# Expert stage of a mixture-of-experts kernel: padding rows indexed beyond the bounds check of the row scatter, in place of spare rows

## The chip, the core and the metric

One core of one Trainium2 chip runs the whole program. The metric is the device time of one execution in microseconds; of the kernel before, three runs gave 1060.15, 1060.57 and 1061.70, median 1060.57.

## What is computed

An audio tower of three parts on 8 sequences of 8192 tokens with 128 features, all in float32. Tokens are pooled by 16 with a softmax over each chunk, which leaves 8 x 512 = 4096 rows. A gated attention block with convolutions follows. The last part is a mixture of experts, and it is what the change touches:

```python
logits = x @ Wr                                   # 64 experts
probs = softmax(logits); top_w, top_i = top_k(probs, 6)
top_w = top_w / sum(top_w)
routed = sum over e of swiglu(x, Wg[e], Wu[e], Wd[e]) * gate[:, e]
out = shared + routed + x
```

Each of the 4096 rows goes to six of 64 experts, so there are 24,576 pairs of a row and an expert.

## The kernel before, in words

**Stages.** Pooling (`pool_chunks`), attention and routing (`attend_and_route`), the plan of the expert blocks (`plan`), the experts (`experts`) and the sum of the six outputs of each row (`combine`) run one after the other, each but the plan in a block of its own; engines are ordered by semaphores that the code writes out by hand. The order of the attention steps is a written list (`ORDER`, line 403).

**Dispatch.** While a sequence's routing is being worked out, POOL scatters its normalised rows by indirect DMA into the DRAM table `xs` (line 965, 192 scatters of 128 rows). A row there holds 146 numbers: 128 features, six expert numbers, six places and six weights. A place is the number of the row of the DRAM table `ys` that will take the output of this row and expert; places start at `PLACE0` (line 277) and are made by an iota (line 554). Each expert owns a region of `xs`; behind its last row 128 rows of zeros with -1 in the last 18 columns are written (line 390), so that a block which is only partly filled reads rows that no expert claims.

**Plan.** Experts' regions are cut into blocks of 128 rows. There are always 256 blocks (`BLOCKS`, line 275), enough for any routing. A block holds rows of one expert; the last block of an expert is filled up with padding rows, and blocks beyond the last expert carry the expert number 64 and hold padding alone.

**Experts.** 256 blocks go in 64 groups of four (`GR`), as a software pipeline of three stages with two buffers. SP loads a group's rows (line 1257). PE turns them (1280), multiplies with gate and up weights (1292), turns the hidden rows (1303) and multiplies with the down weights (1311); ACT copies and applies silu (1322, 1328); DVE multiplies (1340), copies (1378) and scales the output by its weight into `e_out` (1387). DVE also finds for every row its place and weight among the six, by comparing the six expert numbers with the block's (1351, 1356, 1362). A padding row matches none, so its place comes out as 0. For such rows line 1365 computes a spare row, from the table `nowhere` (made once by POOL, line 320: block x 128 + partition), and line 1373 adds it, which gives the index `e_dest`. The spare rows are the first 256 x 128 rows of `ys`, which nobody reads. POOL scatters each block's 128 output rows of 512 B to `ys` (line 1267), one indirect DMA a block, four a group, 256 in all. POOL waits for `e_out` and `e_dest` of the group; DVE may write `e_dest` and `e_out` of a group only when the scatters of two groups earlier have landed (lines 1372 and 1386). At the end POOL waits for all of them (line 1272), and the stage's block ends.

**Combine.** SP and ACT load `ys` from `PLACE0` on (lines 1425, 1448), DVE and PE add the six rows of a token (1442, 1458 to 1464), and SP stores the result (1431).

Of the kernel before, what the change touches and what calls it, by code (L numbers as in the profile page):

```python
# [18 lines left out]
ALU = mybir.AluOpType  # L19
# [254 lines left out]
REGION = N + P  # L274
BLOCKS = -(-(-(-(N * K + NE * (P - 1)) // P)) // 4) * 4
ROW = D + 3 * K
PLACE0 = BLOCKS * P


def plan(nc, mem, sem, ctx, xs, psP):  # L280

    base, ident, iota = mem["base"], mem["ident"], mem["iota"]
    tile_e, tile_row, tile_eb, nowhere = (mem[n] for n in ("tile_e", "tile_row", "tile_eb", "nowhere"))
    HB = BLOCKS // P
    def sb(name, shape, dt=F32):
        return ctx.enter_context(nc.sbuf_tensor(name, shape, dt))

    region = sb("p_region", [P, NE])
    cnt = sb("p_count", [P, NE])
    cnti = sb("p_count_int", [P, NE], I32)
    msk = sb("p_masked_int", [P, NE], I32)
    padded = sb("p_padded", [P, NE])
    ends, starts, shift = sb("p_ends", [P, NE]), sb("p_starts", [P, NE]), sb("p_shift", [P, NE])
    zero_e = sb("p_zero_e", [P, NE])
    first = sb("p_first", [P, HB])
    cmp = sb("p_cmp", [P, HB, NE])
    te, tr, valid, sh = (sb("p_" + n, [P, HB]) for n in ("te", "tr", "valid", "sh"))  # L300
    tails = sb("p_tails", [1, NE], I32)
    ZP = 32
    zeros = sb("p_zeros", [ZP, P // ZP, ROW])
    teb = sb("p_te_bcast", [P, HB, P])
    er = sb("p_te_row", [1, BLOCKS])
    pk = sb("p_packed", [1, BLOCKS // 4])
    made, chain, turned, tails_ok, tailed = (sem("p_made"), sem("p_step"), sem("p_turned"), sem("p_tails_ok"),
                                             sem("p_tailed"))
    cols = sem("p_cols_ok")
    spread = sem("p_spread")  # L310

    def on_pool(pool):
        nc.gpsimd.iota(region[:, :], [[REGION, NE]], base=1, channel_multiplier=0,
                       allow_small_or_imprecise_dtypes=True).then_inc(made, 1)
        nc.gpsimd.iota(first[:, :], [[P * P, HB]], base=0, channel_multiplier=P,
                       allow_small_or_imprecise_dtypes=True).then_inc(made, 1)
        nc.gpsimd.memset(zero_e[:, :], 0.0).then_inc(made, 1)
        nc.gpsimd.memset(zeros[:, :, 0:D], 0.0).then_inc(made, 1)
        nc.gpsimd.memset(zeros[:, :, D:ROW], -1.0).then_inc(made, 1)
        nc.gpsimd.iota(nowhere[:, :], [[P, BLOCKS]], base=0, channel_multiplier=1,  # L320
                       allow_small_or_imprecise_dtypes=True).then_inc(made, 1)

    def on_dve(dve):
        n = [0]

        def step(ins):

            n[0] += 1
            ins.then_inc(chain, 1)
            dve.wait_ge(chain, n[0])  # L330

        dve.wait_ge(made, 6)
        nc.vector.tensor_scalar(tails[0:1, :], base[0:1, :], -1.0, None, ALU.add).then_inc(tails_ok, 1)
        step(nc.vector.tensor_tensor(cnt[:, :], base[:, :], region[:, :], ALU.subtract))
        step(nc.vector.tensor_scalar(cnt[:, :], cnt[:, :], float(P - 1), None, ALU.add))
        step(nc.vector.tensor_copy(cnti[:, :], cnt[:, :]))
        step(nc.vector.tensor_scalar(msk[:, :], cnti[:, :], -P, None, ALU.bitwise_and))
        step(nc.vector.tensor_copy(padded[:, :], msk[:, :]))
        step(nc.vector.tensor_tensor_scan(ends[:, :], padded[:, :], zero_e[:, :], 0.0, ALU.add, ALU.add))
        step(nc.vector.tensor_tensor(starts[:, :], ends[:, :], padded[:, :], ALU.subtract))  # L340
        step(nc.vector.scalar_tensor_tensor(out=shift[:, :], in0=starts[:, :], scalar=1.0, in1=region[:, :],
                                            op0=ALU.add, op1=ALU.subtract))

        f3 = first[:, :].unsqueeze(2).to_broadcast([P, HB, NE])
        step(nc.vector.tensor_tensor(cmp[:, :, :], ends[:, :].unsqueeze(1).to_broadcast([P, HB, NE]), f3,
                                     ALU.is_le))
        step(nc.vector.tensor_reduce(te[:, :], cmp[:, :, :], AX.X, ALU.add))
        step(nc.vector.tensor_copy(teb[:, :, :], te[:, :].unsqueeze(2).to_broadcast([P, HB, P])))

        step(nc.vector.tensor_scalar(valid[:, :], te[:, :], float(NE), None, ALU.is_lt))  # L350
        step(nc.vector.tensor_scalar(te[:, :], te[:, :], float(NE - 1), None, ALU.min))
        step(nc.vector.tensor_tensor(cmp[:, :, :], iota[:, :].unsqueeze(1).to_broadcast([P, HB, NE]),
                                     te[:, :].unsqueeze(2).to_broadcast([P, HB, NE]), ALU.is_equal))
        step(nc.vector.tensor_tensor(cmp[:, :, :], cmp[:, :, :],
                                     shift[:, :].unsqueeze(1).to_broadcast([P, HB, NE]), ALU.mult))
        step(nc.vector.tensor_reduce(sh[:, :], cmp[:, :, :], AX.X, ALU.add))
        step(nc.vector.tensor_tensor(tr[:, :], first[:, :], sh[:, :], ALU.subtract))
        nc.vector.tensor_tensor(tr[:, :], tr[:, :], valid[:, :], ALU.mult).then_inc(cols, 1)
        dve.wait_ge(turned, 1)

        nc.vector.tensor_copy(tile_eb[:, :], psP[:, 0:BLOCKS]).then_inc(spread, 1)
        step(nc.vector.tensor_scalar(er[0:1, :], psP[0:1, 0:BLOCKS], float(NE - 1), None, ALU.min))
        e4 = er[0:1, :].rearrange("o (g n) -> o g n", n=4)
        step(nc.vector.tensor_copy(pk[0:1, :], e4[:, :, 3]))
        for m in (2, 1, 0):
            step(nc.vector.scalar_tensor_tensor(out=pk[0:1, :], in0=pk[0:1, :], scalar=float(NE), in1=e4[:, :, m],
                                                op0=ALU.mult, op1=ALU.add))
        nc.vector.tensor_copy(tile_e[0:1, :], pk[0:1, :])
        step(nc.vector.tensor_copy(tile_row[0:1, :], psP[0:1, BLOCKS:2 * BLOCKS]))
        dve.wait_ge(spread, 1)  # L370

    def on_pe(pe):
        pe.wait_ge(cols, 1)
        for h in range(HB):

            nc.tensor.matmul(psP[:, h * P:(h + 1) * P], teb[:, h, :], ident[:, :], start=True, stop=True)
        for h in range(HB):
            mm = nc.tensor.matmul(psP[0:1, BLOCKS + h * P:BLOCKS + (h + 1) * P], tr[:, h:h + 1],
                                  ident[:, :], start=True, stop=True)
        mm.then_inc(turned, 1)  # L380

    def clear_tails(eng, engine, first):

        eng.wait_ge(tails_ok, 1)
        eng.wait_ge(made, 6)
        with eng.Fori(0, NE // 2 // 4) as t:
            rows = nc.values_load_multi_w_load_instructions(
                tails[0:1, bass.ds(t * 4 + first, 4)], engines=(engine,), min_val=0, max_val=NE * REGION - P)[1]
            for row in rows:
                eng.dma_start(xs[bass.ds(row, P), :].rearrange("(z r) f -> z (r f)", z=ZP),  # L390
                              zeros[:, :, :].rearrange("z r f -> z (r f)")).then_inc(tailed, 16)

    def on_sp(sp):
        clear_tails(sp, mybir.EngineType.SP, 0)
        sp.wait_ge(tailed, 16 * NE)

    def on_act(act):
        clear_tails(act, mybir.EngineType.Activation, NE // 2)

    return on_pool, on_dve, on_pe, on_sp, on_act  # L400


# [770 lines left out]
def experts(nc, mem, sem, xs, ys):  # L1173
# [1 line left out]


    gu, down, ident, tile_e, tile_row = (mem[n] for n in ("gu", "down", "ident", "tile_e", "tile_row"))
    tile_eb, nowhere = mem["tile_eb"], mem["nowhere"]
    GR = 4
    NG = BLOCKS // GR  # L1180
    with ExitStack() as ctx:
# [79 lines left out]
        def _(pool):  # L1261
            def store(g, q):
# [3 lines left out]
                for n in range(GR):  # L1266
                    pool.indirect_dma_start(  # L1267
                        out=ys, out_offset=bass.IndirectOffsetOnAxis(ap=dest[:, q, n:n + 1], axis=0),
                        in_=yb[:, q, n, :], in_offset=None).then_inc(stored[q], 16)
            pipeline(pool, s3b=store)  # L1270
            for q in range(2):
                pool.wait_ge(stored[q], 16 * GR * (NG // 2))
# [62 lines left out]
        def _(dve):  # L1335
# [9 lines left out]
            def find_places(g, q):  # L1345

                def tiles(table):
# [14 lines left out]
                nc.vector.tensor_reduce(found_e[:, q, :, :], at_e[:, :, :, :], AX.X, ALU.add).then_inc(placed, 1)  # L1362

                dve.wait_ge(placed, g + 1)
                nc.vector.scalar_tensor_tensor(out=off[:, q, :], in0=found_e[:, q, :, 0], scalar=0.0, in1=tiles(nowhere),
                                               op0=ALU.is_equal, op1=ALU.mult).then_inc(offed, 1)

            def index_places(g, q):
                dve.wait_ge(offed, g + 1)
# [97 lines left out]
def build(nc, x, tok_wT, par_d, proj_w, out_w, cosT, sinT, wr, shared_gu, shared_d, gu, down, out):  # L1467

    with ExitStack() as ctx:
# [20 lines left out]
        with nc.Block() as block:  # L1490
# [24 lines left out]
            "gu": arena[:, 0:NE * 2 * F],  # L1515
            "down": arena[:, NE * 2 * F:],
            "tile_eb": sb("tile_eb", [P, BLOCKS]),
            "nowhere": sb("nowhere", [P, BLOCKS]),
            "iota": sb("iota", [P, NE]),
            "base": sb("next_row", [P, NE]),  # L1520
            "tile_e": sb("tile_e", [1, BLOCKS // 4], I32),
# [61 lines left out]
```

## Time and profile before

| | |
|---|---|
| median of three runs | 1060.57 us (1060.15 to 1061.70) |
| the profiled execution | 1063.51 us, of which the span from first to last instruction 1061.8 us |
| mean granted TensorE clock | 0.901 of full speed |
| busy | PE 77%, DVE 72%, POOL 70%, ACT 44% |
| expert stage, first to last scatter | 688.93 to 1016.09 us |

Times within the profile count from the start of the span. "Busy" is time inside instructions; what an engine's queue spends between them is given as idle time with what ended it, and "issue" stands for a gap in which the engine waited for nothing that the profile shows. POOL is the engine whose queue issues indirect DMAs; the row of such an instruction is the time in which POOL prepares it, not the transfer.

### The profile page before, as it was taken

How to read it: one execution, taken by the hardware profiler on the slowest of the kernel's cores; microseconds unless marked ns; L12 is line 12 of the kernel's file. 1: busy time of each engine (PE TensorE's matmuls, PEld its weight loads, DVE VectorE, ACT ScalarE, POOL GpSimd, SP SyncE). 2: the span in 40 equal slices, each digit the busy share in tenths (PEclk: the TensorE clock that was granted, in tenths of full speed). 3: DMA queues.
4: the chain of work that ended last, by engine and by line, in shares of the span. 5: the costliest groups of instructions: out<-in, count | busy, mean ns of one | idle time of the engine just before them, and what ended most of it. 6: DMA issues, size and time to landing. Idle time of an engine off the chain costs nothing. (4 is left out here: it accounts for less than half of the span.)

```text
span 1061.8 us, 18748 instructions
## 1 busy us (share of the span) xinstructions
PE 817.1 (77%) x3676; PEld 530.4 (50%) x3677; DVE 765.9 (72%) x2047; ACT 465.4 (44%) x920; POOL 739.5 (70%) x777
## 2 busy tenths in 40 slices
PE   6999999998378977977887640487877777777726
PEld 3555555553244444544454430366666666666515
DVE  3999999999499999999986451255555555555526
ACT  4777777776275746646633320122222222222100
POOL 3999999999232288788877776077777777777720
PEclk9999999999599988988969675699999999999857
DMA  5333343431000011111111777343344343344259
GB/s 206 129 133 143 121 156 119 142 135 40 1 0 1 9 40 46 49 46 43 52 46 54 273 312 192 88 118 111 108 111 114 97 120 108 108 112 110 76 215 356
DMA packets 82357, 117.84 MB, mean 111 GB/s; under 512 B 13840, under 2 KB 51088, under 8 KB 81296
## 3 DMA queue, kind: packets, MB, share of 16 engines
q1 hardware_dynamic: 64272, 77.58, 23.2%
q0 software_dynamic: 14336, 31.16, 8.5%
q10 hardware_dynamic: 3712, 8.69, 2.5%
q8 instruction: 13, 0.21, 0.1%
q14 instruction: 24, 0.20, 0.1%
HBM read 79.36 MB, written 38.01 MB: 111 GB/s over the span
## 5 line engine op out<-in xcount | busy, mean ns | idle before, releaser
L1267 POOL DMA_INDIRECT ys<-e_out,e_dest x256 | 246.2, 962 | 110.5 <-issue 80.1
L965 POOL DMA_INDIRECT xs<-scatter_rows,r_slot_int x192 | 199.6, 1040 | 58.4 <-issue 55.4
L208 POOL TENSOR_TENSOR x_weighted<-x_T,x_exp 128x512 f32<-128x512 f32 x128 | 162.8, 1272 | 27.7 <-ACT x_exp L200 27.7
L1292 PE MATMUL ps_eG<-arena,e_rows_T 128*128 x512 | 131.3, 401 | 27.5 <-issue 23.8
L162 PE MATMUL ps_logit<-x_T,tok_wT_sb 128*128 128x512 f32 x256 | 131.4, 596 | 0.0
L1328 ACT ACTIVATE e_silu<-ps_eG 128x256 f32<-128x256 f32 x128 | 49.2, 384 | 174.9 <-PE ps_eG L1292 174.4
L1292 PEld LDWEIGHTS ps_eG<-arena,e_rows_T 128*128 128x128 f32 x512 | 94.3, 194 | 53.2 <-issue 42.3
L154 PEld LDWEIGHTS ps_xT<-ident,x_in 128*128 128x128 f32 x512 | 64.6, 142 | 75.7 <-issue 75.2
L180 ACT ACTIVATE x_T<-ps_xT 128x512 f32<-128x512 f32 x128 | 76.5, 597 | 52.9 <-PE ps_xT L154 52.9
L170 PE MATMUL ps_logit<-x_max_bias,x_minus 128*128 128x512 f32 x192 | 98.6, 595 | 0.9 <-ACT x_max_bias L187 0.9
L233 DVE TENSOR_REDUCE x_max<-ps_logit 128x32 f32<-128x512 f32 x128 | 87.5, 683 | 13.6 <-PE ps_logit L162 13.5
L1373 DVE TENSOR_TENSOR e_dest<-e_place_weight,e_off 128x4 int32<-128x4 f32 x64 | 10.7, 166 | 115.6 <-DMA ys<-e_out,e_dest 115.6
L259 DVE TENSOR_REDUCE x_wsum<-x_weighted 128x32 f32<-128x512 f32 x128 | 86.2, 674 | 0.0
L1322 ACT ACTIVATE e_rows_T<-ps_eX 128x512 f32<-128x512 f32 x64 | 38.2, 597 | 106.7 <-PE ps_eX L1280 105.8
L154 PE MATMUL ps_xT<-ident,x_in 128*128 128x128 f32 x512 | 77.5, 275 | 9.3 <-DMA x_in<-in_x 9.3
L1303 PE MATMUL ps_eH<-ident,e_hidden 128*128 128x128 f32 x256 | 42.1, 287 | 40.0 <-DVE e_hidden L1340 39.9
L1311 PE MATMUL ps_eY<-arena,e_hidden_T 128*128 x512 | 70.1, 281 | 0.9 <-DVE e_hidden_T L1378 0.9
L1311 PEld LDWEIGHTS ps_eY<-arena,e_hidden_T 128*128 128x128 f32 x512 | 66.7, 195 | 7.8 <-issue 3.8
L213 POOL TENSOR_TENSOR x_exp_halves<-x_exp 128x256 f32<-128x256 f32 x96 | 69.8, 727 | 0.0
L162 PEld LDWEIGHTS ps_logit<-x_T,tok_wT_sb 128*128 128x128 f32 x256 | 46.1, 191 | 45.9 <-issue 42.3
L1280 PE MATMUL ps_eX<-ident,e_rows 128*128 128x128 f32 x256 | 39.4, 278 | 34.8 <-DMA e_rows<-xs 34.8
L200 ACT ACTIVATE x_exp<-ps_logit,par 128x512 f32<-128x512 f32 x96 | 64.9, 677 | 0.0
(206 smaller groups left out, 1622.1 us busy)
## 6 DMA issues: line engine op xcount, KB each, us to landing
x_in<-in_x SPq DMA_DIRECT2D x32, 1024.0 KB, 5.2
e_rows<-xs SPq DMA_DIRECT2D x256, 73.0 KB
arena<-in_gu SPq DMA_DIRECT2D x4, 2048.0 KB, 20.5
arena<-ys SPq DMA_DIRECT2D x8, 768.0 KB, 18.3
arena<-ys ACTq DMA_DIRECT2D x8, 768.0 KB, 19.8
arena<-in_down SPq DMA_DIRECT2D x4, 1024.0 KB, 22.7
ys<-e_out,e_dest POOLq DMA_INDIRECT x256
xs<-scatter_rows,r_slot_int POOLq DMA_INDIRECT x192
```

Of the source, the lines that this page charges most:

```text
L154: mm = nc.tensor.transpose(psX[v % 2][:, a * P:(a + 1) * P], xin[:, n, k, a * D:(a + 1) * D], ident[:, :])
L162: nc.tensor.matmul(psL[v % R][:, :], wT[:, :], xT[:, v, :], start=True, stop=True)\
L170: nc.tensor.matmul(psL[v % R][:, :].rearrange("d (g c) -> d g c", g=GU), minus[:, :], mb[:, v % R, :].unsqueeze(2).to_broadcast([P, GU, CH ...
L180: nc.scalar.activation(xT[:, v, :].rearrange("d (g a q) -> d a g q", g=GU, a=A), psX[v % 2][:, :].rearrange("d (a g q) -> d a g q", a=A, g ...
L208: nc.gpsimd.tensor_tensor(xe[:, v % R, :], xT[:, v, :], ex[:, v % R, :], ALU.mult)\
L213: nc.gpsimd.tensor_tensor(eh[:, v % R], e3[:, :, 0:CHUNK // 2], e3[:, :, CHUNK // 2:], ALU.add)\
L233: nc.vector.tensor_reduce(mx[:, v % 2, :], psL[v % R][:, :].rearrange("d (g c) -> d g c", g=GU), AX.X, ALU.max).then_inc(maxed, 1)
L259: nc.vector.tensor_reduce(wsum[:, n, k, :], src, AX.X, ALU.add).then_inc(wsummed, 1)
L965: nc.gpsimd.indirect_dma_start(out=xs, out_offset=bass.IndirectOffsetOnAxis(ap=sli[:, b % 2, c // K, c % K:c % K + 1], axis=0), in_=rows[: ...
L1267: pool.indirect_dma_start(out=ys, out_offset=bass.IndirectOffsetOnAxis(ap=dest[:, q, n:n + 1], axis=0), in_=yb[:, q, n, :], in_offset=None ...
L1292: mm = nc.tensor.matmul(psG[2 * q + m][:, n * 2 * F:(n + 1) * 2 * F], xT[:, q, (2 * m + n) * P:(2 * m + n + 1) * P], gu[:, bass.ds(es[n] * ...
L1311: mm = nc.tensor.matmul(psY[:, n * P:(n + 1) * P], hTt[:, q, n * P:(n + 1) * P], down[:, bass.ds(es[n] * D, D)], start=True, stop=True)
```

## The change

Padding rows get an index above the bound that the scatter is given (`bounds_check=PLACES`, 24,576; rows with a larger index are left out and raise no error). `PLACE0` becomes 1, so the first real place is row 1 and the table `ys` shrinks from 57,344 to 24,577 rows. The table `nowhere` and its iota go; line 1365 gives 49,152 where the place is 0, and 0 elsewhere.

```diff
-PLACE0 = BLOCKS * P
+PLACE0, PLACES = 1, N * K
...
-        nc.gpsimd.iota(nowhere[:, :], [[P, BLOCKS]], base=0, channel_multiplier=1,
-                       allow_small_or_imprecise_dtypes=True).then_inc(made, 1)
...
-        dve.wait_ge(made, 6)
+        dve.wait_ge(made, 5)
...
-        eng.wait_ge(made, 6)
+        eng.wait_ge(made, 5)
...
                     pool.indirect_dma_start(
                         out=ys, out_offset=bass.IndirectOffsetOnAxis(ap=dest[:, q, n:n + 1], axis=0),
-                        in_=yb[:, q, n, :], in_offset=None).then_inc(stored[q], 16)
+                        in_=yb[:, q, n, :], in_offset=None, bounds_check=PLACES, oob_is_err=False).then_inc(stored[q], 16)
...
-                nc.vector.scalar_tensor_tensor(out=off[:, q, :], in0=found_e[:, q, :, 0], scalar=0.0, in1=tiles(nowhere),
-                                               op0=ALU.is_equal, op1=ALU.mult).then_inc(offed, 1)
+                nc.vector.tensor_scalar(off[:, q, :], found_e[:, q, :, 0], 0.0, float(2 * PLACES), ALU.is_equal, ALU.mult)\
+                  .then_inc(offed, 1)
```

## Rows read from the trace of the kernel before

**Rows 1.** The page's first part: busy us, share of the span, instructions.

```profile
PE 817.1 (77%) x3676; PEld 530.4 (50%) x3677; DVE 765.9 (72%) x2047; ACT 465.4 (44%) x920; POOL 739.5 (70%) x777
```

**Rows 2.** Busy time by stretch, expert stage and combine.

```profile
core 0: us, PE busy (x) PEld busy (x) DVE busy (x) ACT busy (x) POOL busy (x), PEclk, DMA share, GB/s
...
693.99:1008.79 314.80, 245.49 (x1464) 201.41 (x1462) 174.80 (x547) 82.71 (x182) 236.55 (x246) 0.98 0.38 107
1008.79:1016.09 7.30, 0.00 (x0) 0.00 (x0) 0.00 (x0) 0.00 (x0) 5.77 (x6) 0.50 0.16 54
1016.09:1020.52 4.43, 0.00 (x0) 0.00 (x0) 0.00 (x0) 0.00 (x0) 0.00 (x0) 0.50 0.04 15
1020.52:1061.80 41.28, 22.76 (x70) 17.96 (x70) 23.21 (x44) 1.92 (x5) 0.00 (x0) 0.71 0.97 356
```

**Rows 3.** The page's costliest groups: busy us, mean ns, idle us before, releaser.

```profile
L1267 POOL DMA_INDIRECT ys<-e_out,e_dest x256 | 246.2, 962 | 110.5 <-issue 80.1
L965 POOL DMA_INDIRECT xs<-scatter_rows,r_slot_int x192 | 199.6, 1040 | 58.4 <-issue 55.4
```

**Rows 4.** Waits in the stretch 640 to 1040: total us, times, longest us.

```profile
DVE e_dest L1373 <- DMA ys<-e_out,e_dest: 115.6, 62, 3.5
...
POOL ys L1267 <- issue: 80.1, 252, 2.0
...
POOL ys L1267 <- DVE e_out L1387: 30.4, 4, 29.5
```

**Rows 5.** Timeline of POOL: start us, us, instruction, idle before it.

```profile
688.93 0.96 POOL L1267 DMA_INDIRECT ys<-e_out,e_dest  x1 [29.47 <-DVE e_out L1387]
690.19 0.96 POOL L1267 DMA_INDIRECT ys<-e_out,e_dest  x1 [0.30 <-issue]
691.46 0.96 POOL L1267 DMA_INDIRECT ys<-e_out,e_dest  x1 [0.30 <-issue]
692.72 0.96 POOL L1267 DMA_INDIRECT ys<-e_out,e_dest  x1 [0.30 <-issue]
693.99 0.96 POOL L1267 DMA_INDIRECT ys<-e_out,e_dest  x1 [0.31 <-issue]
```

**Rows 6.** Timeline of all engines, end of the expert stage.

```profile
1015.13 0.96 POOL L1267 DMA_INDIRECT ys<-e_out,e_dest  x1 [0.31 <-issue]
1020.52 6.35 SPq L1425 DMA_DIRECT2D arena<-ys  x8
```

**Rows 7.** Timeline of DVE: the expert stage's start, and later.

```profile
687.40 0.69 DVE L1387 TENSOR_TENSOR e_out<-ps_eY,e_place_weight 128x512 f32<-128x512 f32 x1
...
691.56 0.69 DVE L1387 TENSOR_TENSOR e_out<-ps_eY,e_place_weight 128x512 f32<-128x512 f32 x1
...
695.92 0.16 DVE L1373 TENSOR_TENSOR e_dest<-e_place_weight,e_off 128x4 int32<-128x4 f32 x1 [2.08 <-DMA ys<-e_out,e_dest]
...
802.24 0.68 DVE L1387 TENSOR_TENSOR e_out<-ps_eY,e_place_weight 128x512 f32<-128x512 f32 x1
...
807.24 0.68 DVE L1387 TENSOR_TENSOR e_out<-ps_eY,e_place_weight 128x512 f32<-128x512 f32 x1
```

**Rows 8.** Lines 320 and 1365: ns min/median/max, first and last start us.

```profile
L320 POOL IOTA nowhere<- x1: 345/345/345, 280.6 to 280.6; 128x256 f32 x1
...
L1365 DVE SCALAR_TENSOR_TENSOR e_off<-e_place_weight,nowhere x64: 161/164/165, 677.5 to 999.5; 128x4 f32<-128x4 f32 x64
L1365 DVEq ALU_OP  x60: 40/40/40, 698.1 to 999.4; - x60
```

**Rows 9.** Lines 1267 (from 700 us on), 965 and 1090, the same view.

```profile
L1267 POOL DMA_INDIRECT ys<-e_out,e_dest x243: 955/962/994, 699.0 to 1008.8; - x122
...
L965 POOL DMA_INDIRECT xs<-scatter_rows,r_slot_int x192: 957/962/1457, 367.0 to 658.5; - x192
...
L1090 DVE TENSOR_SCALAR ln_var<-ln_mv x8: 169/170/171, 351.9 to 614.8; 128x4 f32<-128x4 f32 x8
```

**Rows 10.** DMA queue of POOL's scatters, 700 to 1000 us: packets, MB, share.

```profile
q0 software_dynamic: 7488, 15.35, 14.6%
```

**Rows 11.** Costliest groups of POOL between 380 and 470 us.

```profile
L965 POOL DMA_INDIRECT xs<-scatter_rows,r_slot_int x56 | 60.4, 1079 | 16.8 <-issue 16.0 <-DVE r_slot_int L1152 0.9
```

More of the change, by code:

```diff
@@ L276 @@
 ROW = D + 3 * K
-PLACE0 = BLOCKS * P
+PLACE0, PLACES = 1, N * K
 def plan(nc, mem, sem, ctx, xs, psP):
     base, ident, iota = mem["base"], mem["ident"], mem["iota"]
-    tile_e, tile_row, tile_eb, nowhere = (mem[n] for n in ("tile_e", "tile_row", "tile_eb", "nowhere"))
+    tile_e, tile_row, tile_eb = (mem[n] for n in ("tile_e", "tile_row", "tile_eb"))
     HB = BLOCKS // P
@@ L1177, in experts @@
     gu, down, ident, tile_e, tile_row = (mem[n] for n in ("gu", "down", "ident", "tile_e", "tile_row"))
-    tile_eb, nowhere = mem["tile_eb"], mem["nowhere"]
+    tile_eb = mem["tile_eb"]
     GR = 4
@@ L1517, in build @@
             "tile_eb": sb("tile_eb", [P, BLOCKS]),
-            "nowhere": sb("nowhere", [P, BLOCKS]),
             "iota": sb("iota", [P, NE]),
```

## The prediction

> **What bounds the kernel now.** I read the page's totals first, then stretches by stage, then the expert stage's groups, its waits and its timeline. The totals show PE, DVE and POOL all at 70 to 77% of the span, so no engine can be named from them [rows 1]. By stage it is plainer: from 693.99 to 1008.79 us POOL is busy 236.55 of 314.80 us and PE 245.49, with DMA at a share of 0.38; then 7.30 us in which only POOL works, 4.43 us in which nothing does, and 41.28 us of combining at a DMA share of 0.97 [rows 2]. The change lies in the middle of this, in the row scatter of line 1267.
>
> That scatter is issued 256 times by POOL, 962 ns busy each [rows 3]. Of the idle time before them 80.1 us in 252 gaps (0.318 us each) is put down to "issue", and 30.4 us to DVE, nearly all of it the 29.47 us before the first group [rows 4, 5]. So one scatter costs 1.27 to 1.28 us of POOL's queue, back to back: the starts 690.19, 691.46, 692.72, 693.99 are 1.27 us apart, and from the first (688.93) to the last (1015.13) there are 255 steps in 326.20 us, 1.279 us each [rows 5, 6]. A group of four takes 5.1 us. DVE's rows show the same from the other side: the output of a group (line 1387) starts at 687.40 and 691.56, 4.16 us apart, while POOL has no backlog; from the third on, DVE waits for the landing of an earlier scatter before it may write the indices (line 1373, 115.6 us in all), and outputs come 5.0 us apart (802.24, 807.24) [rows 4, 7]. **POOL's issue of scatters sets the period, 5.1 us; the rest of the stage could go at 4.16.** DMA bytes don't: share 0.38 [rows 2].
>
> **The change part by part.** The stage scatters 64 groups x 4 blocks x 128 = 32,768 rows, of which 4096 x 6 = 24,576 are real; 8,192 (a quarter, 64 blocks' worth) are padding. Counting the reference's own choice of experts on its inputs, 226 blocks hold a real row, 162 of them no padding, and the last 30 are padding alone.
>
> *Removed.* (1) A 128x256 iota on POOL, 345 ns, once, at 280.6 us in set-up [rows 8]; POOL has its first scatter at 367.0 us [rows 9], so nothing waits on it: 0. (2) A quarter of the scatter's bytes, 8,192 x 512 B = 4.2 MB. The queue that carries them uses 14.6% of the DMA engines [rows 10] and all queues together 0.38 [rows 2], so this is idle time made longer: 0 in mid-stage. (3) At the stage's end the last issue starts at 1015.13, ends at 1016.09, and the combine's first loads are issued at 1020.52 [rows 6]. After another fourth scatter (692.72 + 0.96 = 693.68) the waiting DVE goes on at 695.92, 2.24 us later [rows 5, 7]. That is a landing with data; the last blocks have none afterwards. What such a landing costs is in no row: between 0 and 2.2 us saved, I take the middle, -1 us. The Trainium skill ("DMA: Bandwidth & Descriptors", Anatomy of one DMA) puts most of a DMA's fixed 2 us down to the write receipt of the memory; by it this term would be nearly -2 us. No row here parts receipt from issue.
>
> *Replaced.* Line 1365's scalar_tensor_tensor on 128x4 (median 164 ns, x64) becomes a tensor_scalar on 128x4, for which line 1090's 170 ns stands [rows 8, 9]: +6 ns x 64 = +0.4 us of DVE, in front of the 115.6 us in which DVE waits anyway: 0. Its address arithmetic, 40 ns x 60, goes with it, equally covered. Were the cover gone (POOL faster), the two would be -2 us together. The wait for `made` counts 5 in place of 6: 0.
>
> *Moved.* Places start at row 1 in place of 32,768, so the combine reads from byte 512 on, same lengths and strides: 0, with 1 us either way kept for the stage that is at 0.97 DMA. Queues, order and waits stay.
>
> *Added.* Each of the 256 scatters now compares every index with a bound. **Here the profile has no row**: every indirect DMA before goes without. Its nearest rows are the instruction's own: 955 to 994 ns in the expert stage whatever the engines do beside it, and 957/962/1457 (least, median, most) for the 584-byte rows of line 965 [rows 9]. So bytes don't price it; what the issue is made of (fixed part, part per row) isn't seen. Upward I bound it by the worst of these, +0.495 us x 256 = +127 us; downward by the rest of the stage, which can't follow faster than 4.16 us: (5.1 - 4.16) x 62 = -58 us. I take the row nearest in kind, the same instruction on the same queue at its median: +0.
>
> Sum: 0 + 0 - 1 + 0 + 0 = -1 us. The profiled execution lasted 1063.5 (span 1061.8), so it would be 1062.5; the median of the three runs was 1060.57, and by it the forecast is 1059.6. Anything within 0.2% (2.1 us) can't be told from no change.
>
> **Rivals.**
> *The check makes the issue dearer (slower).* Place: POOL's queue, line 1267, which has no slack, so each added ns counts 256 times. It decides from +8 ns on (2.1 / 256). For: 128 more comparisons on the engine that binds, and a program that must drop rows has to keep its read and write sides alike, which needs work even where no row is dropped. Line 965 shows the same instruction at a mean of 1.040 us over its 192 [rows 3], and 1.079 us over the 56 between 380 and 470 us [rows 11]: it does stretch. At that size, +0.117 x 256 = +30: 1090. At the bound, 1187. Against: the instruction is as long for 146 numbers a row as for 128, so it isn't at a limit that every little thing moves.
>
> *The check is a branch taken row by row (much slower).* If following each row's own decision cost as much again as the whole issue does now, +0.962 x 256 = +246: 1307. For it speaks only that a row left out is a decision per row; against it, that 128 rows are prepared in 0.96 us now, which leaves 7.5 ns for each. The Trainium skill ("GPSIMD Engine Reference", 3.1 Elementwise) states that data-dependent branching costs about 12 cycles an element on this engine; as an estimate by that page, 128 x 12 at its 1.2 GHz would be 1.28 us a scatter and over 300 us in all. No row here shows such a branch.
>
> *Dropped rows cost nothing to issue (faster).* If the 962 ns were all per row, a quarter of it gone would be 0.24 x 256 = -62 us, cut by the 4.16 us floor; half of it per row gives -31: about 1030, anywhere from 1003 to 1057. For: issue time looks like work per row, since it doesn't move with bytes. It would show as uneven durations, the last 30 scatters shortest. Then PE, 245.49 of 314.80 us busy [rows 2], and the chain through DVE are next in line. Against: a check in each row eats some of it.
>
> *The drop doesn't happen* (the bound is not applied, or the rows are still sent elsewhere): the queue moves as much as before, 15.35 MB from 700 to 1000 us [rows 10]; time 1060.6.
>
> **How the numbers follow.** Unchanged issue, 0.40: 1059.6, with 1057.5 to 1062. Dearer, 0.30: 1063 to 1187, most of it under 1105. A branch by row, 0.02: 1307. Cheaper, 0.23: 1003 to 1057. No drop, 0.05: 1060.6. The range takes the middle cases, the upper part of the cheaper one and the lower two thirds of the dearer: 1036 to 1105; the likeliest case's own is 1057.5 to 1062. Faster by over 0.2% (under 1058.4): 0.23 and a fifth of the unchanged case, about 0.31. Slower (over 1062.7): 0.30, 0.02 and a little: 0.33. Same: 0.36.
>
> **What would show it.** Right: line 1267 still x256 at 962 ns with 0.30 gaps, output copies 5.0 us apart, queue 0 fewer bytes by 4.2 MB, combine start after the last issue about 1 us sooner than 4.43. Dearer: a longer mean or gap at line 1267 and a stage longer by 256 times it, while PE and DVE keep their busy times. Cheaper: shorter and uneven durations, DVE's 115.6 us of waits melting. Wrong altogether: a change in the attention stage before 688 us, or in the combine's 41.28 us by over 1 us.

## The result and the profile after

The changed kernel takes **1067.22 us** (median of four runs, 1066.91 to 1067.90) against 1061.06 us before: ratio 1.006, 95% interval 1.0042 to 1.0077. It is slower by 4.5 to 8.2 us. The forecast was 1059.6 us, no change.

Of the changed kernel, the DMA queue that carries POOL's scatters (packets, MB, share), the two groups of scatters on its page, and line 1267's scatter alone (ns min/median/max). The file is two lines shorter there, so line 1267 is now line 1265:

```profile
q0 software_dynamic: 14336, 27.00, 7.5%
...
L1265 POOL DMA_INDIRECT ys<-e_out,e_dest x256 | 250.9, 980 | 109.4 <-issue 72.9
L963 POOL DMA_INDIRECT xs<-scatter_rows,r_slot_int x192 | 199.1, 1037 | 57.8 <-issue 55.7
```

```profile
L1265 POOLq MOVE  x256: 29/29/38, 687.0 to 1013.0; - x128
L1265 POOL DMA_INDIRECT ys<-e_out,e_dest x256: 978/979/1012, 687.8 to 1018.6; - x128
```

Every scatter got longer, from a median of 962 to 979 ns, with hardly any spread: those of the last groups, which carry padding alone, too. The scatters that the change doesn't touch (line 963) did not [rows 3]. The same queue of the kernel before, over the whole program:

```profile
q0 software_dynamic: 14336, 31.16, 8.5%
```

So it moves 4.16 MB less, as the change says, in exactly as many packets. In front of each scatter stands a register move of 29 ns that was not there, which I hadn't foreseen.

From the first scatter to the last, the kernel before and the changed one (columns as in [rows 2]):

```profile
688.93:1015.13 326.20, 250.15 (x1492) 205.50 (x1491) 178.29 (x557) 84.08 (x185) 245.20 (x256) 0.97 0.38 106
...
687.79:1018.58 330.79, 251.29 (x1492) 206.47 (x1490) 179.98 (x557) 84.06 (x185) 249.92 (x255) 0.97 0.34 93
```

There are 330.79 us where there were 326.20: +4.6 us, or 18 ns in each of 255 steps. The first scatter comes 1.1 us earlier than before, which is no effect of the change: a second trace of the kernel before (`move_only` below) has it at 687.9. The combine's first load is issued here:

```profile
1018.58 0.98 POOL L1265 DMA_INDIRECT ys<-e_out,e_dest  x1 [0.30 <-issue]
1023.85 6.35 SPq L1423 DMA_DIRECT2D arena<-ys  x8
```

That is 4.29 us after the last scatter's end, 4.43 before [rows 6], and the combine then takes 41.25 us to the end of the span of 1065.1, 41.28 before [rows 2].

### The profile page after: what moved, and what is told of

Its sections match the earlier page's. It is cut to its first block and busy times, and to the rows that moved or that the text cites. A ratio compares the mean times of both kernels' runs of the same rounds, so it can differ in the third digit from the quotient of the medians.

```text
span 1065.1 us, 18943 instructions
## 1 busy us (share of the span) xinstructions
PE 817.5 (77%) x3676; PEld 530.4 (50%) x3677; DVE 767.4 (72%) x2047; ACT 465.4 (44%) x920; POOL 743.5 (70%) x776
## 3 DMA queue, kind: packets, MB, share of 16 engines
q0 software_dynamic: 14336, 27.00, 7.5%
## 5 line engine op out<-in xcount | busy, mean ns | idle before, releaser
L1265 POOL DMA_INDIRECT ys<-e_out,e_dest x256 | 250.9, 980 | 109.4 <-issue 72.9
L1371 DVE TENSOR_TENSOR e_dest<-e_place_weight,e_off 128x4 int32<-128x4 f32 x64 | 10.7, 167 | 125.6 <-DMA ys<-e_out,e_dest 125.6
```

The costliest lines, as they stand in the source:

```text
L1265: pool.indirect_dma_start(out=ys, out_offset=bass.IndirectOffsetOnAxis(ap=dest[:, q, n:n + 1], axis=0), in_=yb[:, q, n, :], in_offset=None ...
```

## The experiments

Four theories were to be told apart. *Check*: a scatter that has a bound is prepared more slowly, whatever it drops. *Drop*: the rows left out cost the time. *Move*: the register move does. Later, *DVE*: the new form of line 1365 takes part. Each kernel is compared with the kernel before on the same chip; three of them ran in one execution only.

**check_only**: the kernel before, with a bound that nothing exceeds.

```diff
-                        in_=yb[:, q, n, :], in_offset=None).then_inc(stored[q], 16)
+                        in_=yb[:, q, n, :], in_offset=None, bounds_check=PLACE0 + N * K - 1,
+                        oob_is_err=False).then_inc(stored[q], 16)
```

> The kernel before with a bound on the scatter that no index passes: no row is dropped, spare rows stay, the bytes stay. Theory 'check' (a scatter with a bound is prepared slower, whatever is dropped): line 1267 at about 979 ns in place of 962, first to last scatter about 330.8 us in place of 326.2, time about 1065 to 1066. Theory 'drop' (rows left out cost the time): 962 ns and 1061. Theory 'move' (the register move in front of each scatter): as 'check', since the move is there too.

Measured 1068.48 us against 1061.69, ratio 1.0064 (1.0051 to 1.0078). The scatter's line:

```profile
L1267 POOL DMA_INDIRECT ys<-e_out,e_dest x256: 977/978/1012, 688.7 to 1019.4; - x128
```

The whole loss, with no row dropped and all 31.16 MB moved. *Drop* is out. "Check" and "move" remain.

**bound_once**: the changed kernel, its bound in a register that is loaded once.

```diff
+            bound = pool.alloc_register("e_bound")
+            pool.reg_mov(bound, PLACES)
...
-                        in_=yb[:, q, n, :], in_offset=None, bounds_check=PLACES, oob_is_err=False).then_inc(stored[q], 16)
+                        in_=yb[:, q, n, :], in_offset=None, bounds_check=bound, oob_is_err=False).then_inc(stored[q], 16)
```

> The changed kernel with its bound put into a register once, ahead of the loop, so that no register move stands in front of a scatter. Theory 'move': scatters back at 962 ns and 326 us from first to last, time about 1061. Theory 'check': 979 ns and about 1066, as the changed kernel. Theory 'drop': as the changed kernel.

Measured 1067.20 us, ratio 1.0046 (1.0032 to 1.0060); the moves are gone from the scatter's line, which had one row for them in the changed kernel, and it reads:

```profile
L1268 POOL DMA_INDIRECT ys<-e_out,e_dest x256: 977/978/1012, 688.3 to 1018.9; - x128
```

*Move* is out. The last of the 256 moves starts at 1013.0 in the changed kernel, the scatter that it stands in front of at 1018.6, so POOL's queue does them while earlier scatters are being prepared.

**move_only**: meant as the kernel before with a move in front of each scatter.

```diff
+                    pool.reg_mov(spare, BLOCKS)
                     pool.indirect_dma_start(
```

> The kernel before with a register move in front of each scatter and no bound. Theory 'move': 979 ns a scatter or gaps of 0.32 in place of 0.30 us, about 1066. Theories 'check' and 'drop': no change, 962 ns, 0.30 us, 1061, the moves done while the scatter before is still being prepared.

Measured 1061.63 us against 1061.69. It tests nothing: nobody reads that register, and the trace shows no such move and as many instructions as the kernel before, 18,748, so the program is that of the kernel before. It serves as a second profile of that:

```profile
L1270 POOL DMA_INDIRECT ys<-e_out,e_dest x256: 954/958/992, 687.9 to 1013.0; - x128
```

The same program has its scatters at 958 ns here and at 962 in [rows 9], so the check costs 979 - 962 = 17 to 979 - 958 = 21 ns, and 256 times that is 4.4 to 5.4 us.

**all_dropped**: the changed kernel with every index beyond the bound.

```diff
-                nc.vector.tensor_scalar(off[:, q, :], found_e[:, q, :, 0], 0.0, float(2 * PLACES), ALU.is_equal, ALU.mult)\
+                nc.vector.tensor_scalar(off[:, q, :], found_e[:, q, :, 0], 0.0, float(2 * PLACES), ALU.mult, ALU.add)\
...
-        combine(nc, mem, sem, ys, out)
+        combine(nc, mem, sem, x.rearrange("b s d -> (b s) d"), out)
```

The table `ys` stays unwritten, so the combine reads the input.

> The changed kernel with every index beyond the bound, so all 32,768 rows are dropped; the combine adds up rows of the input x in place of the experts' output. Theory 'check': 979 ns as with a quarter dropped. Theory 'drop': if 8,192 dropped rows cost 4.6 us, 32,768 cost 18 us: 1.03 us a scatter, about 1080. If dropping saves preparation that the check's cost hides: under 979 ns. Bytes of the scatters' queue: 27.00 - 12.58 = 14.4 MB. The last landing, 4.29 us from the last scatter's end to the combine's first load, shows what a landing without data costs, and it should not differ, since the last blocks were empty already.

Measured 1066.83 us, ratio 1.0046 (1.0030 to 1.0061). Its queue and its scatters:

```profile
q0 software_dynamic: 14336, 14.51, 4.6%
```

```profile
L1265 POOL DMA_INDIRECT ys<-e_out,e_dest x256: 977/978/1011, 688.2 to 1018.2; - x128
```

A scatter of which all 128 rows are dropped takes POOL as long as one of which none is. It still sends its 32 packets: 14,336 for the 448 scatters of the program. The queue moves 16.65 MB less than before, where 32,768 rows of 512 B are 16.78 MB, so each dropped row leaves some 4 bytes on it. Dropping saves bytes, and none of POOL's time.

**half_rows**, **half_rows_bound** and **quarter_rows** price a row that is really not given to POOL.

```diff
-                        out=ys, out_offset=bass.IndirectOffsetOnAxis(ap=dest[:, q, n:n + 1], axis=0),
-                        in_=yb[:, q, n, :], in_offset=None).then_inc(stored[q], 16)
+                        out=ys, out_offset=bass.IndirectOffsetOnAxis(ap=dest[0:P // 2, q, n:n + 1], axis=0),
+                        in_=yb[0:P // 2, q, n, :], in_offset=None).then_inc(stored[q], 16)
```

`quarter_rows` has `P // 4` there, `half_rows_bound` also the bound of `check_only`; in all three the combine reads `x`.

> The kernel before, with each scatter taking only the first 64 of its 128 rows (half of the routed output is left out, and the combine adds up rows of the input x in its place). It prices a row that is really not given to POOL. Theory 'fixed' (the preparation is mostly a cost per instruction): line 1267 near 0.9 us. Theory 'per row': near 0.5 us, and then POOL no longer sets the period, which goes toward 4.16 us: some 57 us shorter.

> The same with a bound that no index passes. Theory 'the check costs so much an instruction': scatters 17 to 21 ns longer than in half_rows, as with 128 rows. Theory 'the check costs so much a row': 8 to 11 ns longer.

> The kernel before, each scatter taking the first 32 of its 128 rows (three quarters of the routed output are left out, and the combine adds up rows of the input x in its place). From 958 to 962 ns at 128 rows and 896 at 64, a line gives 1.0 ns a row and 830 ns fixed: 864 ns here. If what 64 rows save is a step (fewer rows for each DMA engine) and no line: 896 again or well under 850.

One execution each: 1042.06, 1049.20 and 1034.11 us, where the kernel before takes 1063.51, 1063.51 and 1063.12. The line of the scatter, in that order:

```profile
L1267 POOL DMA_INDIRECT ys<-e_out,e_dest x256: 891/897/900, 687.1 to 995.5; - x128
```

```profile
L1267 POOL DMA_INDIRECT ys<-e_out,e_dest x256: 910/912/929, 689.8 to 1002.6; - x128
```

```profile
L1267 POOL DMA_INDIRECT ys<-e_out,e_dest x256: 854/861/877, 687.6 to 987.8; - x128
```

With 128, 64 and 32 rows the preparation takes 958 to 962, 897 and 861 ns: 0.95 to 1.1 ns a row on top of some 830. With the gap of 300 ns, a scatter costs POOL 1.13 us before its first row. The line drawn from the first two gave 864 ns for the third. At 64 rows the bound adds 912 - 897 = 15 ns by the medians and 17 by the means (913, 896); at 128 rows 17 to 21. A price per row would have halved, to 8 to 11 ns. **The check is mostly a cost per instruction.** What POOL does in that time no run shows. (Of the 7 us between the two single runs, 2.7 lie ahead of the first scatter, 687.1 against 689.8, and are not the check's.)

**off_two_tensors**: the changed kernel with its `e_off` made by the old form of instruction.

```diff
+        beyond, beyond_ok = sb("e_beyond", [P, GR]), sem("e_beyond_ok")
...
-                nc.vector.tensor_scalar(off[:, q, :], found_e[:, q, :, 0], 0.0, float(2 * PLACES), ALU.is_equal, ALU.mult)\
+                nc.vector.scalar_tensor_tensor(out=off[:, q, :], in0=found_e[:, q, :, 0], scalar=0.0, in1=beyond[:, :],
+                                               op0=ALU.is_equal, op1=ALU.mult)\
```

> The changed kernel with line 1363's tensor_scalar (170 to 464 ns, median 245) made a scalar_tensor_tensor again, whose second operand is a small table that holds 49,152. Theory 'check' (the lost time is POOL's, DVE's longer instruction is covered): e_off at 164 ns, scatters still at 979 ns, DVE's wait for landings somewhat longer, time about 1067 as the changed kernel. Rival 'DVE' (the held tensor_scalar delays a group's output and so takes part in the loss): 1 to 2 us faster than the changed kernel.

The table is filled once at the block's start. Measured 1067.24 us, ratio 1.0043 (1.0030 to 1.0056), beside 1067.22 for the changed kernel. `e_off` is back at a mean of 164 ns (median 161), the scatters stay at 978. The two times come from different comparisons, in which the kernel before took 1063.12 and 1061.06 us, so they alone don't settle it. What does: from the first scatter to the last there are 330.7 us (688.5 to 1019.2) beside 330.79, and `check_only`, which also has the old form, has the whole loss. *DVE* is out.

**filled_groups**: if a scatter costs its issue whatever it carries, padding is saved only by not issuing. This is the kernel before, without a bound; the plan counts the pairs of groups that hold a real row, and each engine loads the count for its loop.

```diff
+        step(nc.vector.tensor_scalar(pf[:, :], ends[0:1, NE - 1:NE], float(8 * P - 1), None, ALU.add))
...
+        step(nc.vector.tensor_scalar(mem["pairs"][:, :], pf[:, :], 1.0 / (8 * P), float(-LEAST), ALU.mult, ALU.add))
...
+            pairs = read(kind, mem["pairs"], 0, 1, NG // 2 - LEAST)[0] + LEAST
...
-            with eng.Fori(2, NG // 2) as t:
+            with eng.Fori(2, pairs) as t:
...
-            for g in range(NG, NG + 2):
-                turn(g, g % 2)
+            turn(pairs * 2, 0, 2)
+            turn(pairs * 2 + 1, 1, 3)
```

> The kernel before with its expert loops ending behind the last group that holds a real row: the plan counts pairs of groups, the engines load the count. 226 blocks of 256 hold rows, so 58 groups are worked in place of 64 and 24 scatters of padding are never issued. Theory 'each scatter costs its issue, whatever it carries': 24 x 1.28 = 31 us less, about 1031. Rival: the count comes late, or another engine's queue is longer at the loop's end: 1035 or more. No bound is used.

**1030.68 us against 1063.51, ratio 0.9697 (0.9683 to 0.9710)**: 32.8 us less.

```profile
L1276 POOL DMA_INDIRECT ys<-e_out,e_dest x232: 952/958/987, 689.6 to 984.4; - x116
```

From the first scatter to the last there are 294.8 us in place of 326.2; 24 scatters fewer at 1.28 us are 30.7 us of that. Another 2 us are at the stage's end, where the combine's first load comes 2.5 us after the last scatter and not 4.43:

```profile
984.37 0.95 POOL L1276 DMA_INDIRECT ys<-e_out,e_dest  x1 [0.31 <-issue]
987.79 7.19 SPq L1434 DMA_DIRECT2D arena<-ys  x8
```

The runs with fewer rows a scatter, and `filled_groups_bound`, show the shorter end too; every run of 256 scatters of 128 rows has the longer. Where the two part can be read from the traces. POOL's wait for all landings (line 1272) is over at the same distance from the last scatter's end, 1017.4 - 1016.09 = 1.3 us before and 986.6 - 985.32 = 1.3 us here. Behind it the block ends with a drain on POOL's queue, and that is what differs, first in the kernel before, then here:

```profile
L1181 POOLq DRAIN  x1: 2677/2677/2677, 1017.6 to 1017.6; - x1
...
L1188 POOLq DRAIN  x1: 717/717/717, 986.8 to 986.8; - x1
```

It is 2677 ns in all seven traces with the longer end, `all_dropped` among them, and 717 ns in the five with the shorter. What the drain waits for stays open.

**filled_groups_bound**: the changed kernel with the same loops.

> The changed kernel with the same shorter loops: 232 scatters with a bound. Theory 'check': 232 x 0.020 = 4.6 us slower than filled_groups, about 1036. If dropping the remaining padding rows helped in any way once the empty groups are gone, it would be less than that.

Measured 1035.59 us, ratio 0.9744 (0.9729 to 0.9759): 4.9 us slower than `filled_groups`, where 232 scatters by 17 to 21 ns are 3.9 to 4.9. Of the 29,696 rows in those scatters 5,120 are still padding and dropped (26.98 MB on the queue beside 29.58), and the bound costs the same.

## Why the prediction was wrong

- **What bounds the stage** was right. POOL's issue of scatters set the period before and sets it after, and a price of 17 to 21 ns at that place appears in full, 256 times.
- **The step that failed is "Added"**, where the check was taken at +0 because the instruction's own median was the nearest row. It measured +17 to 21 ns, +4.4 to 5.4 us in all, and that turned a forecast of -1 us into a loss. The text itself said that 8 ns would decide; with a price that no row shows and a threshold below 1% of the instruction, "unchanged" deserved less than the largest chance. The rival "the check makes the issue dearer" had its place, its mechanism and its sign right. Its size, +0.117 us taken from line 965's stretched scatters, was six times too much: they have no bound, and what stretches them stays open (last section).
- **"Dropped rows cost nothing to issue"** is refuted by `all_dropped`: they cost as much as live ones. Its argument, that a time which doesn't move with bytes looks like work per row, was wrong too. The work per row is 1.0 ns; 830 of 960 ns are fixed. Bytes are in neither part: rows of 584 and 512 B have one median [rows 9].
- **"A branch taken row by row"** is refuted by `check_only`. By the rule of the Trainium skill quoted with it ("GPSIMD Engine Reference", 3.1 Elementwise) it would have been, as an estimate, 1.28 us a scatter; `check_only` shows 0.02.
- **The end of the stage**, -1 us, measured -0.14 (4.43 to 4.29), and the term was read from an untypical row. Its 2.24 us was the longest of 62 such landings in the kernel before; the median, from the end of a group's fourth scatter to line 1373 two groups later, is 1.37 us. Without a row of data it is 1.23 us (`all_dropped`), beside 1.37 in `check_only`, whose scatters take POOL as long. So the part that data could save was 0.14 us, and the last landing shows the same, 1.3 us before and 1020.7 - 1019.56 = 1.1 us after:

```profile
L1272 POOLq EVENT_SEMAPHORE  x1: 17/17/17, 1017.4 to 1017.4; - x1
...
L1270 POOLq EVENT_SEMAPHORE  x1: 17/17/17, 1020.7 to 1020.7; - x1
```

  Most of the 4.43 us is the drain behind it, 2677 ns before and after. The Trainium skill ("DMA: Bandwidth & Descriptors", Anatomy of one DMA) lays most of the fixed time on the write receipt, by which the term would have been nearly -2. The traces don't bear out that leaving the rows away saves it. The empty scatters do still send their packets and semaphores, so what their landing waits for isn't shown.
- **"Replaced"** was off by more than an order in size (+6 ns taken; 291 ns on the mean against 164, +127 measured, 8 us in all) and right in effect. Little of that is time of DVE: its next instruction comes no later for it (last section), and in the stretch above DVE is busy 1.7 us more, not 8. DVE still waits 125.6 us for landings, and 126.9 in `off_two_tensors` with the short form.
- **"Removed"** (iota, bytes) and **"Moved"** (places from row 1) came out at nothing, as predicted.
- **The range**, 1036 to 1105, does hold the 1067.22 us, by the share of the rival; the likeliest case's own, 1057.5 to 1062, doesn't.

Of the 6.2 us between the medians, 4.4 to 5.4 are the check's. The interval (4.5 to 8.2) reaches down to that, so the check alone can account for the loss, though a second cause of a microsecond isn't excluded; in five comparisons the ratio of a kernel with 256 bounded scatters was 1.0060, 1.0064, 1.0046, 1.0046 and 1.0043.

## What to carry to other kernels

In these runs, of 32 to 128 rows a scatter, an indirect scatter was paid mostly per instruction: 1.13 us of POOL's queue fixed and 1 ns a row, and a row dropped by a bounds check was paid like any other. So where POOL's queue sets the pace, leave out whole scatters, as the shorter loops did, and do without the bound. Denser blocks should do the same, which wasn't run; and where DMA bytes set the pace, the bound could be worth its 20 ns, which no run here shows. Before taking an unseen price at zero, divide what a measurement can tell by the number of times it is paid: at 8 ns of 962 in a queue without slack, zero is a bet.

## What was unexpected

The tensor_scalar of line 1363 on 128x4, in place of a scalar_tensor_tensor of the same size, takes anything from 170 to 464 ns:

```profile
L1363 DVE TENSOR_SCALAR e_off<-e_place_weight x64: 170/245/464, 676.7 to 1002.4; 128x4 f32<-128x4 f32 x64
```

The timeline of the changed kernel shows what it waits for:

```profile
788.03 0.98 POOL L1265 DMA_INDIRECT ys<-e_out,e_dest  x1 [0.30 <-DVE e_out L1385]
...
788.60 0.41 DVE L1363 TENSOR_SCALAR e_off<-e_place_weight 128x4 f32<-128x4 f32 x1
...
788.67 0.69 DVE L1376 COPY e_hidden_T<-ps_eH 128x512 f32<-128x512 f32 x1
```

It starts at 788.60, POOL's preparation ends at 788.03 + 0.98 = 789.01, and so does it. Of the 64, those that start between 0.51 and 0.77 us into a preparation nearly all end 0.96 to 1.00 us into it, however late they began; those that begin earlier or later mostly last 0.17 us. The old form in the same place, in `off_two_tensors`, is steady (161/161/225). The hold costs DVE next to nothing: the copy behind it starts at 788.67, while it is held, and takes its usual 0.69 us. From the start of `e_off` to the end of that copy the mean is 0.96 us in the changed kernel, 0.96 in `off_two_tensors` and 0.98 in the kernel before.

The Trainium skill ("SBUF — State Buffer", Who interferes with whom) says that tensor_scalar can enter a mode in which DVE takes the port pair that it shares with GpSimd, and that the one that issues second waits for the first; the trace agrees in that DVE's instruction ends with POOL's. It differs in that the page has the second wait for the whole of the first, and here an instruction that begins in the first 0.43 us of a preparation isn't held. No run tested the mode itself. It may also be why line 965's scatters, amid DVE's work in the attention stage, stretch to 1457 ns [rows 9] where those of the expert stage don't; no run took that apart.

The second surprise is that dropping rows saves bytes and not one packet.
